# First attention's scores as one product of 96 rows on stacked queries and keys, and its query tiles in the order 0, 3, 1, 2

## Chip, cores and metric

One Trainium2 chip, the program on all 8 of its cores. The time is device microseconds of the slowest core. Four cores share a sequence of the batch; each runs the first layer's attention for the whole sequence and ends with 128 rows of the output.

## What is computed

A decoder block of two layers on x (2 x 512 x 1024), each layer with attention, cross attention, a feed-forward part and a normalisation behind each. The change touches the first layer's attention alone:

```python
qkv = jnp.einsum('btc,oc->bto', x, w_attn)          # 32 heads of 32
q, k = _apply_rope(q, cos, sin), _apply_rope(k, cos, sin)
scores = jnp.einsum('bhqd,bhkd->bhqk', q, k) / sqrt(32)
attn = softmax(where(causal, scores, -inf))
y = einsum('bhqk,bhkd->bhqd', attn, v) + (softmax over 10 prefix keys) @ (prefix values)
out = einsum('btc,oc->bto', y, w_proj)
```

All matrix work is done in pairs of float16 numbers: a value is a high half and a low half (the rest), and a product of two values is three products, high x high, high x low, low x high.

## The kernel before

`stage_attention0` works in eight groups of four heads (128 features). A group is a round of 16 slots, and every engine walks through the same slots in its own order, so that work of three groups overlaps. In the slots of a round TensorE projects queries, keys and values of the coming group, a quarter of a 128-row tile per slot (`project`). GpSimd applies the rotation to queries and keys (`rope`). Twice a round (`QK_AT`, slots 10 and 18) TensorE turns two tiles of them (`turn_qk`, L306), a slot later ScalarE writes the high halves (`qk_hi`, L449) and VectorE the low ones (`qk_lo`, a helper's line, L70, told by its tile qkT_l). They lie with four heads of 32 features one under the other on 128 partitions.

From slot 20 of a round on the scores of its group follow, 16 units of one head and one query tile. A unit's keys reach only to its tile's end: 128, 256, 384 or 512. Tiles come in the order of `ORDER`. Two heads are scored together, every second slot (`scores`, L320): three products of 32 rows for each of the two, which lie on different rows of the array and in two banks. VectorE adds the mask and finds the maximum (`biased_scores`, L521), two units at once; ScalarE takes the exponential a slot after a unit's own (L476). Three slots after its own TensorE turns the unit's probabilities (L330), ScalarE and VectorE split them, and after five slots they meet the values (`attend`, L254 to L256). Behind the last group's projection the slots hold the column sums of the context and the output projection (`context_sums` L377, `project_out` L388 to L390).

SP issues all loads in a fixed order: at given slots a quarter of a group's weights (`load_w`, L216), once VectorE or GpSimd has split the one before it in that buffer (`w_lo`), and a piece of the context or of the output weights (`load_piece`, L223), once `p_done` says that its buffer is free. A wait on SP holds up all that comes behind it. ScalarE takes a context piece up at L459. After the last slot's loads SP issues the four loads of x (L248), which the next stage adds, and waits for them (L207); the stage ends when all engines are through.

Second attention, later in the program, already scores with a product of 96 rows (L1307): its queries are stacked by SP's copies at L1256.

Of the kernel before, what the change touches and what calls it, by code (L numbers as in the profile page):

```python
# [17 lines left out]
F16 = mybir.dt.float16  # L18
# [14 lines left out]
G = 4  # L33
# [45 lines left out]
def stage_attention0(nc, m, d):  # L79
    with ExitStack() as ctx:  # L80
# [5 lines left out]
        UNITS, WINS = NG * ROUND, NG * TT  # L86
        START = ROUND + G
        SLOTS = START + UNITS + 3 * G
        ORDER = (3, 0, 2, 1)
        EXP, TURN, LOW, ATTEND = 1, 3, 4, 5  # L90

        LIN, SC, PT, OB = m.ps[0:2], m.ps[2:4], m.ps[4:6], m.ps[6:8]
# [3 lines left out]
        w_h, w_l = sb("w_h", [P, 2, KT, QKV], F16), sb("w_l", [P, 2, KT, QKV], F16)  # L96
        pre = sb("pre", [P, KT, NPRE], F32)
        pre_p = sb("pre_p", [P, KT, 2, NPRE], F16)
        qkT_h, qkT_l = sb("qkT_h", [P, 2, 2, T], F16), sb("qkT_l", [P, 2, 2, T], F16)
        v_h, v_l = sb("v_h", [P, 3, TT, P], F16), sb("v_l", [P, 3, TT, P], F16)  # L100
        qk = sb("qk", [P, 2, 2 * P], F32)
        t1, t2 = sb("t1", [P, 2 * P], F32), sb("t2", [P, 2 * P], F32)
# [13 lines left out]
        apT_h, apT_l = sb("apT_h", [GP, TT, P], F16), sb("apT_l", [GP, TT, P], F16)  # L116
        y, ya = sb("y", [P, 2, P], F32), sb("ya", [P, P], F32)

        STAGING = 2
        p_st = (m.xo[:, :], m.xoT[:, :, :].rearrange("p k t -> p (k t)"))  # L120
        x_st = m.s1[:, 0:KT // 2, :].rearrange("p i (k t) -> p i k t", k=KT)
# [9 lines left out]
        ak_step, ak_hi, ak_done, av_turned, avz_hi, avz_done = (sem(n) for n in ("ak_step", "ak_hi", "ak_done", "av_turned", "avz_hi", "avz_done"))  # L131
        rope_part, rope_done = sem("rope_part"), sem("rope_done")
        qkt_ready, qkt_hi, qkt_lo = sem("qkt_ready"), sem("qkt_hi"), sem("qkt_lo")
        s_ready, waited, biased, exp_done = sem("s_ready"), sem("waited"), sem("biased"), sem("exp_done")
        pt_ready, pt_hi, pt_lo, av_done = sem("pt_ready"), sem("pt_hi"), sem("pt_lo"), sem("av_done")
        as_ready, as_max, as_sub, as_exp, as_sum = (sem(f"as_{n}") for n in ("ready", "max", "sub", "exp", "sum"))
# [70 lines left out]
        with nc.Block() as block:  # L207
            @block.sync
            def _(sp):
                def load_w(lg, n):  # L210

                    if lg in (1, 2):
                        sp.wait_ge(w_first, 4 * (lg - 1) + n + 1)
                    elif lg:
                        sp.wait_ge(w_lo, 4 * (lg - 3) + n + 1)
                    sp.dma_start(w_st[:, n * WK:(n + 1) * WK, :], d["w_attn"][lg, :, n * WK:(n + 1) * WK, :])\  # L216
                        .then_inc(w_in[n], 16)

                def load_piece(n):
                    if n >= STAGING:  # L220
                        sp.wait_ge(p_done, n - STAGING + 1)
                    src = d["ctx_rows"][:, n, :] if n < KT else d["w_proj"][:, n - KT, :]
                    sp.dma_start(p_st[n % STAGING], src).then_inc(p_in[n % STAGING], 16)  # L223
                for n, (t, k) in enumerate(XT):
                    if n < 4:
                        load_w(0, n)
                    sp.dma_start(x_at(n), d["xT"][:, t, k, :]).then_inc(xT_in[n], 16)
                for dst, src in ((m.ident, d["c_ident"]), (bias, d["c_mask"]), (bm, d["c_bm"])):
                    sp.dma_start(dst[:, :], src).then_inc(const_in, 16)
                sp.dma_start(pre[:, :, :], d["preT"]).then_inc(const_in, 16)  # L230
                sp.dma_start(cos[:, :, :, :], d["c_cos"]).then_inc(const_in, 16)
                sp.dma_start(sin[:, :, :, :], d["c_sin"]).then_inc(const_in, 16)
                sp.dma_start(gate[:, :], d["L0_attn_gating"].partition_broadcast(P)).then_inc(const_in, 16)
                for dst, src in ((m.q1_scale, d["L0_xattn_x1_scale"]), (m.q1_zp, d["L0_xattn_x1_zp"]),
                                 (m.q2_scale, d["L0_xattn_x2_scale"]), (m.q2_zp, d["L0_xattn_x2_zp"])):
                    sp.dma_start(dst[:, :], src.partition_broadcast(P)).then_inc(q_in, 16)
                for n in range(4):
                    load_w(1, n)
                for n in range(STAGING):
                    load_piece(n)  # L240
                for s in range(SLOTS):
                    lg = s // ROUND + 2
                    if s % ROUND in w_at(s) and lg < NG:
                        load_w(lg, w_at(s).index(s % ROUND))
                    if s in PREP_AT and PREP_AT[s] + STAGING < PIECES:
                        load_piece(PREP_AT[s] + STAGING)
                for t in range(TT):
                    sp.dma_start(m.x[:, t, :], d["x"][t * P:(t + 1) * P, :]).then_inc(x_in, 16)  # L248
                sp.wait_ge(x_in, 16 * TT)

            @block.tensor
            def _(pe):
# [56 lines left out]
                def scores(u):  # L309

                    w, n = u // G, key_len(u)
                    g = w // TT
                    q = slice(tile_of(w) * P, (tile_of(w) + 1) * P)
                    if u % ROUND == 0:
                        pe.wait_ge(qkt_lo, 2 * (g + 1))
                    wait(pe, biased, u)
                    for p in range(3):
                        for j in (u % G, u % G + 1):
                            rows = slice(j * HD, (j + 1) * HD)
                            mm = pe.matmul(SC[j % 2][:, 0:n], (qkT_l if p == 2 else qkT_h)[rows, g % 2, 0, q],  # L320
                                           (qkT_l if p == 1 else qkT_h)[rows, g % 2, 1, 0:n],
                                           start=(p == 0), stop=(p == 2), tile_position=(j * HD, 0))
                            if p == 2:
                                mm.then_inc(s_ready, 1)

                def turn_probs(u):
                    pe.wait_ge(exp_done, u + 1)
# [18 lines left out]
                def prefix_scores(g):  # L346
# [8 lines left out]
                    pe.wait_ge(ak_done, g + 1)  # L355
                    for i in range(TT):
                        q = slice(ORDER[i] * P, (ORDER[i] + 1) * P)
                        mm = three(LIN[0][:, i * GP:(i + 1) * GP], qkT_h[:, g % 2, 0, q], qkT_l[:, g % 2, 0, q],
                                   akz_h[:, g % 2, :], akz_l[:, g % 2, :], True, True)
                    mm.then_inc(as_ready, 1)  # L360

# [39 lines left out]

                for s in range(SLOTS):
                    j, at, lg = s % G, s % ROUND, lg_of(s)
                    if j % 2 == 0 and (u := unit(s, 0)) is not None:
                        scores(u)
                    if (u := unit(s, TURN)) is not None:
                        turn_probs(u)
# [24 lines left out]
            def _(act):  # L432
# [13 lines left out]

                def qk_hi(lg, n):
                    act.wait_ge(qkt_ready, 2 * lg + n + 1)
                    act.activation(qkT_h[:, lg % 2, :, n * 2 * P:(n + 1) * 2 * P], LIN[1][:, :].rearrange("p (z t) -> p z t", z=2),  # L449
                                   ACT.Copy).then_inc(qkt_hi, 1)  # L450

                def piece(n):
# [56 lines left out]
            def _(dve):  # L509
# [52 lines left out]
                def qk_lo(lg, n):  # L562
                    dve.wait_ge(qkt_hi, 2 * lg + n + 1)
                    at = slice(n * 2 * P, (n + 1) * 2 * P)
                    split_lo(dve, qkT_l[:, lg % 2, :, at], LIN[1][:, :].rearrange("p (z t) -> p z t", z=2), 1.0,
                             qkT_h[:, lg % 2, :, at]).then_inc(qkt_lo, 1)

                def piece(n):
                    rows = p_st[n % STAGING]
# [30 lines left out]
                for s in range(SLOTS):  # L600
                    j, at, lg = s % G, s % ROUND, lg_of(s)
                    if (u := unit(s, LOW)) is not None:
                        n = key_len(u)
                        dve.wait_ge(pt_hi, u + 1)
                        split_lo(dve, pT_l[:, u % 4, 0:n], PT[u % 2][:, 0:n], 1.0, pT_h[:, u % 4, 0:n]).then_inc(pt_lo, 1)
                    if j % 2 == 0 and (u := unit(s, 0)) is not None:
                        biased_scores(u)
                        biased_scores(u + 1)
                    if j == 1 and (w := window(s, 2)) is not None:
                        normalise(w)  # L610
                    for g, t in finished(s - 1):
# [1248 lines left out]
```

## Time and profile before

| | |
|---|---|
| median of 3 runs | 648.11 us (645.32 to 656.61) |
| the profiled execution's own time | 646.84 us |
| its span (slowest core, core 7) | 645.1 us |
| spans of the other cores | 628.4 to 644.6 us |
| TensorE busy | 554.8 us (86%) |
| VectorE, ScalarE, GpSimd busy | 447.5, 338.2, 270.5 us |
| first attention | from the start to about 327 us |

Busy time of TensorE counts a product from its start to its modelled end, and products overlap. What one costs is the step from its start to the next one's start where nothing is waited for. A row of the timeline has the start, the time covered, the engine, the line, the operation, what is written and read, the shape, and how many it merges; in brackets how long the engine had been idle and what ended that. SPq is SP's DMA queue: its rows are issues, and a transfer lands later.

### The profile page before, as it was taken

The page shows a single profiled execution, that of the slowest core. Times are in us where ns is not written, and L with a number is a line of the kernel's source. Part 1 is how long each engine was busy: PE and PEld are TensorE (multiplying, and loading weights), DVE is VectorE, ACT ScalarE, POOL GpSimd, SP SyncE. Part 2 cuts the span into 40 slices and gives each one's busy share as a digit, 9 for nine tenths or more (in the row PEclk, how much of TensorE's full clock was granted, in tenths as well). Part 3 has the DMA queues.
Part 4 walks back from the last instruction along what each step waited for, and adds up shares of the span by engine and source line. Part 5 has one row for each costly group of instructions (what it writes and reads, how often), then busy time and mean ns, then how long its engine had stood idle before and what let it go on. Part 6 is the DMA issues. An engine that isn't in the chain of part 4 may idle for free. (4 is left out here: it accounts for less than half of the span.)

```text
span 645.1 us, 13632 instructions; the slowest of 8 cores (628.4 to 645.1 us)
## 1 busy us (share of the span) xinstructions
PE 554.8 (86%) x5128; PEld 355.8 (55%) x5128; DVE 447.5 (69%) x1079; ACT 338.2 (52%) x790; POOL 270.5 (42%) x316
## 2 busy tenths in 40 slices
PE   3769999999999999999988879999987988788642
PEld 1335666666666666666533435555885665785220
DVE  3556868787778687868556887888336887785554
ACT  4346676676767675657416322113135985656030
POOL 0365646566647464230009751223315871225120
PEclk9888999999999999999979879999989999689965
DMA  8842313121322500000025350000058870558300
GB/s 241 237 148 83 116 50 116 50 83 58 107 60 72 201 2 2 3 1 2 1 109 193 123 227 35 2 1 2 1 205 279 218 279 26 237 196 187 76 0 33
DMA packets 17073, 65.46 MB, mean 101 GB/s; under 512 B 4080, under 2 KB 5488, under 8 KB 15472
## 3 DMA queue, kind: packets, MB, share of 16 engines
q1 hardware_dynamic: 16464, 61.19, 28.7%
q0 software_dynamic: 544, 3.41, 2.6%
q8 instruction: 41, 0.67, 0.4%
q14 instruction: 24, 0.20, 0.1%
HBM read 66.42 MB, written 0.52 MB: 104 GB/s over the span
## 5 line engine op out<-in xcount | busy, mean ns | idle before, releaser
L279 PE MATMUL bank<-a_w_h,xT 128*128 128x384 f16 x512 | 149.5, 337 | 15.7 <-DVE a_w_l L70 10.0
L482 ACT ACTIVATE a_probsT_h<-bank 128x512 f16<-128x512 f32 (+3 forms) x128 | 55.8, 436 | 62.3 <-PE bank L330 61.6
L279 PE MATMUL bank<-a_w_l,xT 128*128 128x384 f16 x256 | 86.2, 337 | 0.0
L279 PEld LDWEIGHTS bank<-a_w_h,xT 128*128 128x128 f16 x512 | 52.4, 102 | 48.8 <-DVE a_w_l L70 11.8
L476 ACT ACTIVATE a_probs<-a_probs,a_nmax 128x512 f32<-128x512 f32 (+3 forms) x128 | 72.1, 563 | 8.5 <-DVE a_nmax L521 8.1
L521 DVE CUSTOM_DVE_ANT_0 a_probs<-bank,a_bias 128x512 f32<-128x512 f32 (+3 forms) x128 | 57.3, 483 | 21.8 <-PE bank L320 20.4
L656 POOL TENSOR_TENSOR a_t<-a_qk,a_cos 128x256 f32<-128x256 f32 x32 | 24.5, 765 | 106.2 <-ACT a_qk L444 86.8
L70 DVE SCALAR_TENSOR_TENSOR a_probsT_l<-bank,a_probsT_h 128x512 f16<-128x512 f32 (+3 forms) x128 | 61.4, 481 | 7.4 <-ACT a_probsT_h L482 6.5
L330 PE MATMUL bank<-ident,a_probs 128*128 128x128 f32 x320 | 60.0, 286 | 1.2 <-DVE a_probsT_l L70 1.2
L330 PEld LDWEIGHTS bank<-ident,a_probs 128*128 128x128 f32 x320 | 36.3, 140 | 19.6 <-ACT a_probs L476 8.6
L254 PE MATMUL bank<-a_v_h,a_probsT_h 128*128 128x32 f16 x320 | 37.6, 178 | 5.5 <-DVE yT_l L70 5.4
L647 POOL TENSOR_TENSOR a_w_l<-a_w_st,a_w_h 128x768 f16<-128x768 f32 x24 | 40.1, 1671 | 2.0
L840 PE MATMUL bank<-de_w_h,xT 128*128 128x512 f16 x128 | 39.4, 379 | 0.0
L255 PE MATMUL bank<-a_v_l,a_probsT_h 128*128 128x32 f16 x320 | 37.0, 176 | 0.0
L256 PE MATMUL bank<-a_v_h,a_probsT_l 128*128 128x32 f16 x320 | 37.0, 176 | 0.0
L737 POOL TENSOR_TENSOR de_rstd<-de_ve,de_half 128x1 f32<-128x1 f32 x12 | 6.6, 550 | 70.5 <-DVE de_ve L718 70.5
L254 PEld LDWEIGHTS bank<-a_v_h,a_probsT_h 128*128 128x128 f16 x320 | 29.6, 100 | 8.9 <-DVE yT_l L70 8.5
L840 PE MATMUL bank<-s,yT_h 128*128 128x512 f16 x100 | 30.9, 392 | 3.8 <-DVE de_sums L1066 2.0
L279 PEld LDWEIGHTS bank<-a_w_l,xT 128*128 128x128 f16 x256 | 25.5, 100 | 10.2 <-issue 1.5
L660 POOL TENSOR_TENSOR a_t<-a_qk,a_sin 128x128 f32<-128x128 f32 x64 | 30.7, 501 | 0.0
L438 ACT ACTIVATE a_w_h<-a_w_st 128x768 f16<-128x768 f32 x32 | 26.7, 837 | 6.3 <-DMA a_w_st<-in_w_attn 6.3
L255 PEld LDWEIGHTS bank<-a_v_l,a_probsT_h 128*128 128x128 f16 x320 | 27.1, 97 | 1.3
(311 smaller groups left out, 1529.3 us busy)
## 6 DMA issues: line engine op xcount, KB each, us to landing
a_w_st<-in_w_attn SPq DMA_DIRECT2D x32, 384.0 KB, 3.4
de_p_st<-in_w_base SPq DMA_DIRECT2D x8, 512.0 KB, 4.3
s<-in_w_q SPq DMA_DIRECT2D x1, 4096.0 KB, 14.5
l_s<-in_w_xq SPq DMA_DIRECT2D x4, 1024.0 KB, 9.1
l_s<-in_w_o SPq DMA_DIRECT2D x1, 4096.0 KB, 16.7
s<-in_w_xk SPq DMA_DIRECT2D x1, 4096.0 KB, 28.3
l_s<-in_ctxT SPq DMA_DIRECT2D x1, 4096.0 KB, 12.6
l_s<-in_ctx_rows SPq DMA_DIRECT2D x1, 3072.0 KB, 10.8
```

The source lines that it names most:

```text
L70: return eng.scalar_tensor_tensor(out=out, in0=src, scalar=scale, in1=hi, op0=ALU.mult, op1=ALU.subtract)
L254: pe.matmul(out, lh, rh, start=start, stop=False)
L255: pe.matmul(out, lh, rl, start=False, stop=False)
L256: return pe.matmul(out, ll, rh, start=False, stop=stop)
L279: mm = pe.matmul(LIN[i % 2][:, 0:QKV], m.xT[:, i, k, int(p == 2), :], (w_l if p == 1 else w_h)[:, lg % 2, k, :], start=(n == 0), stop=(n = ...
L330: mm = pe.transpose(PT[u % 2][:, c * P:(c + 1) * P], probs[:, u % RING, c * P:(c + 1) * P], m.ident[:, :])
L476: act.activation(probs[:, u % RING, 0:n], probs[:, u % RING, 0:n], ACT.Exp, bias=nmax[:, u % RING:u % RING + 1], scale=-1.0, accum_out=tot ...
L482: act.activation(pT_h[:, u % 4, 0:n], PT[u % 2][:, 0:n], ACT.Copy).then_inc(pt_hi, 1)
L521: dve.tensor_tensor_reduce(probs[:, u % RING, 0:n], SC[u % 2][:, 0:n], bias[:, T - n:T], -1.0, BIG, ALU.add, ALU.min, nmax[:, u % RING:u % ...
L647: pool.tensor_tensor(w_l[:, lg % 2, at, :], w_st[:, at, :], w_h[:, lg % 2, at, :], ALU.subtract).then_inc(w_lo, 1)
L660: pool.tensor_tensor(o2[:, :, :, z * h:(z + 1) * h], src[:, :, :, (1 - z) * h:(2 - z) * h], sn, ALU.mult).then_inc(rope_part, 1)
L840: mm = pe.matmul(bank(n, h)[:, :], lhs(k, int(z == 2)), (rhs_l if z == 1 else rhs_h)[:, k, halves(h)], start=(i == 0), stop=(last and i == ...
```

## The change

The low and high halves of queries and keys go into one tile, qkT, in the order q high, q low, k high, k low. For each half of a group's 512 positions, once its low halves are there, SP copies twelve blocks of it: for each of the four heads, three pairs of 32 rows are put one under the other, (q high, k high), (q high, k low) and (q low, k high). So 96 rows hold one head, and one product over them sums all three products of halves. The copies stand in SP's program a slot after `turn_qk`, ahead of that slot's loads. The stack is double and lies in the memory of m.x, so x is loaded after the last score. Scores are made for one unit in each slot, in alternating banks; VectorE takes one unit in each slot. TensorE waits for the first stack of a group at each window (four heads of a tile), and for the second where the tile is 2 or 3. The order of the tiles is 0, 3, 1, 2 in place of 3, 0, 2, 1.

```diff
-        ORDER = (3, 0, 2, 1)
+        ORDER = (0, 3, 1, 2)
...
-        qkT_h, qkT_l = sb("qkT_h", [P, 2, 2, T], F16), sb("qkT_l", [P, 2, 2, T], F16)
+        qkT = sb("qkT", [P, 2, 4, T], F16)
...
+        stack = m.x[:, :, :].rearrange("p t c -> p (t c)").bitcast(F16).rearrange("p (g j z t) -> p g j z t", g=2, j=G, z=2)
+        STACKS = 3 * G
+        STACK_OF = (slice(0, 4, 2), slice(0, 4, 3), slice(1, 3))
...
+        stacked = [sem(f"stacked{n}") for n in range(2)]
...
+                def stack_qk(g, n):
+
+                    sp.wait_ge(qkt_lo, 2 * g + n + 1)
+                    wait(sp, s_ready, ROUND * (g - 1))
+                    cols = slice(n * 2 * P, (n + 1) * 2 * P)
+                    for j in range(G):
+                        for b, of in enumerate(STACK_OF):
+                            sp.dma_start(stack[b * HD:(b + 1) * HD, g % 2, j, :, cols], qkT[j * HD:(j + 1) * HD, g % 2, of, cols])\
+                                .then_inc(stacked[n], 16)
                 for s in range(SLOTS):
                     lg = s // ROUND + 2
+                    for part in qk_part(s - 1):
+                        stack_qk(*part)
                     if s % ROUND in w_at(s) and lg < NG:
                         load_w(lg, w_at(s).index(s % ROUND))
                     if s in PREP_AT and PREP_AT[s] + STAGING < PIECES:
                         load_piece(PREP_AT[s] + STAGING)
+                sp.wait_ge(s_ready, UNITS)
                 for t in range(TT):
                     sp.dma_start(m.x[:, t, :], d["x"][t * P:(t + 1) * P, :]).then_inc(x_in, 16)
...
-                    if u % ROUND == 0:
-                        pe.wait_ge(qkt_lo, 2 * (g + 1))
-                    wait(pe, biased, u)
-                    for p in range(3):
-                        for j in (u % G, u % G + 1):
-                            rows = slice(j * HD, (j + 1) * HD)
-                            mm = pe.matmul(SC[j % 2][:, 0:n], (qkT_l if p == 2 else qkT_h)[rows, g % 2, 0, q],
-                                           (qkT_l if p == 1 else qkT_h)[rows, g % 2, 1, 0:n],
-                                           start=(p == 0), stop=(p == 2), tile_position=(j * HD, 0))
-                            if p == 2:
-                                mm.then_inc(s_ready, 1)
+                    if u % G == 0:
+                        pe.wait_ge(stacked[0], 16 * STACKS * (g + 1))
+                        if tile_of(w) >= 2:
+                            pe.wait_ge(stacked[1], 16 * STACKS * (g + 1))
+                    wait(pe, biased, u - 1)
+                    pe.matmul(SC[u % 2][:, 0:n], stack[0:3 * HD, g % 2, u % G, 0, q], stack[0:3 * HD, g % 2, u % G, 1, 0:n],
+                              start=True, stop=True).then_inc(s_ready, 1)
...
-                    if j % 2 == 0 and (u := unit(s, 0)) is not None:
+                    if (u := unit(s, 0)) is not None:
                         scores(u)
...
-                    if j % 2 == 0 and (u := unit(s, 0)) is not None:
+                    if (u := unit(s, 0)) is not None:
                         biased_scores(u)
-                        biased_scores(u + 1)
```

The prefix scores, `qk_hi` and `qk_lo` read and write the same halves at their new places in qkT.

## Rows read from the trace of the kernel before

**Rows 1.** Busy time by stretch: length; TensorE, weight loads, VectorE, ScalarE, GpSimd; clock; DMA.

```profile
150.00:175.00 25.00, 24.07 (x282) 15.90 (x281) 20.04 (x61) 17.40 (x50) 16.04 (x18) 1.00 0.22 65
```

**Rows 2.** Timeline, TensorE, around a pair at 512 and a pair at 128 keys.

```profile
158.12 0.33 PE L279 MATMUL bank<-a_w_h,xT 128*128 128x384 f16 x1
158.38 0.39 PE L320 MATMUL bank<-a_qkT_h 32*128 32x512 f16 x2
...
159.13 0.33 PE L330 MATMUL bank<-ident,a_probs 128*128 128x128 f32 x1
...
163.14 0.23 PE L320 MATMUL bank<-a_qkT_h 32*128 32x128 f16 x2
...
163.41 0.33 PE L330 MATMUL bank<-ident,a_probs 128*128 128x128 f32 x1
```

**Rows 3.** Timeline, TensorE, around one 96-row score product of second attention.

```profile
508.82 0.18 PE L1323 MATMUL bank<-l_v_h,l_pT_l 128*128 128x32 f16 x1
508.84 0.38 PE L1307 MATMUL bank<-l_kS,l_qS 96*128 96x512 f16 x1
509.06 0.38 PE L1313 MATMUL bank<-ident,l_probs 128*128 128x128 f32 x2
```

**Rows 4.** Timeline, SP's queue: a small load, and second attention's copies.

```profile
328.25 0.43 SPq L816 DMA_DIRECT2D de_rb<-in_L_ffn_router_b  x1
...
482.87 3.24 SPq L1256 DMA_DIRECT2D l_qS<-l_qT_h  x4
...
485.54 3.05 SPq L1256 DMA_DIRECT2D l_qS<-l_qT_h  x5
```

**Rows 5.** One line's instructions, L1256: from issue to landing.

```profile
DMA to landing us min/median/max: 2.3/8.2/15.2
```

**Rows 6.** Timeline, VectorE, SP and TensorE, where a group's scores begin.

```profile
187.92 0.69 DVE L70 SCALAR_TENSOR_TENSOR a_qkT_l<-bank,a_qkT_h 128x512 f16<-128x512 f32 x1 [1.65 <-ACT a_qkT_h L449]
...
187.11 0.33 SPq L216 DMA_DIRECT2D a_w_st<-in_w_attn  x1
...
198.06 0.23 PE L320 MATMUL bank<-a_qkT_h 32*128 32x128 f16 x2
```

**Rows 7.** Timeline, SP, ScalarE, TensorE and VectorE, at the stage's start.

```profile
33.49 1.73 SPq L216 DMA_DIRECT2D a_w_st<-in_w_attn  x2
...
36.62 0.33 SPq L223 DMA_DIRECT2D xo<-in_ctx_rows  x1
...
49.81 0.33 SPq L223 DMA_DIRECT2D xoT<-in_ctx_rows  x1
...
41.09 1.24 ACT L459 ACTIVATE xo<-xo,q_zp,q_inv 128x1024 f32<-128x1024 f32 x1 [5.78 <-DMA xo<-in_ctx_rows]
...
45.98 1.11 PE L306 MATMUL bank<-ident,a_r 128*128 128x128 f32 x4 [4.26 <-POOL a_r L664]
...
47.76 0.69 DVE L70 SCALAR_TENSOR_TENSOR a_qkT_l<-bank,a_qkT_h 128x512 f16<-128x512 f32 x1 [2.95 <-ACT a_qkT_h L449]
...
58.17 0.23 PE L320 MATMUL bank<-a_qkT_h 32*128 32x128 f16 x2
```

**Rows 8.** Timeline, TensorE, VectorE and SP: last group, stage's end, x.

```profile
291.00 0.39 PE L320 MATMUL bank<-a_qkT_h 32*128 32x512 f16 x2 [1.02 <-DVE a_qkT_l L70]
...
297.90 0.23 PE L320 MATMUL bank<-a_qkT_h 32*128 32x128 f16 x2
...
319.72 0.27 PE L330 MATMUL bank<-ident,a_probs 128*128 128x128 f32 x1
...
325.94 0.29 DVE L70 SCALAR_TENSOR_TENSOR yT_l<-bank,yT_h 128x128 f16<-128x128 f32 x1 [0.88 <-ACT yT_h L497]
...
214.42 2.78 SPq L248 DMA_DIRECT2D x<-in_x  x4
```

**Rows 9.** Waits of SP's queue: engine, line, who ended it, total, times, longest.

```profile
SPq L207 <- DMA x<-in_x: 8.2, 1, 8.2
```

More of the change, by code:

```diff
@@ L357, in prefix_scores @@
                         q = slice(ORDER[i] * P, (ORDER[i] + 1) * P)
-                        mm = three(LIN[0][:, i * GP:(i + 1) * GP], qkT_h[:, g % 2, 0, q], qkT_l[:, g % 2, 0, q],
+                        mm = three(LIN[0][:, i * GP:(i + 1) * GP], qkT[:, g % 2, 0, q], qkT[:, g % 2, 1, q],
                                    akz_h[:, g % 2, :], akz_l[:, g % 2, :], True, True)
@@ L448, in qk_hi @@
                     act.wait_ge(qkt_ready, 2 * lg + n + 1)
-                    act.activation(qkT_h[:, lg % 2, :, n * 2 * P:(n + 1) * 2 * P], LIN[1][:, :].rearrange("p (z t) -> p z t", z=2),
+                    act.activation(qkT[:, lg % 2, 0:4:2, n * 2 * P:(n + 1) * 2 * P], LIN[1][:, :].rearrange("p (z t) -> p z t", z=2),
                                    ACT.Copy).then_inc(qkt_hi, 1)
@@ L564, in qk_lo @@
                     at = slice(n * 2 * P, (n + 1) * 2 * P)
-                    split_lo(dve, qkT_l[:, lg % 2, :, at], LIN[1][:, :].rearrange("p (z t) -> p z t", z=2), 1.0,
-                             qkT_h[:, lg % 2, :, at]).then_inc(qkt_lo, 1)
+                    split_lo(dve, qkT[:, lg % 2, 1:4:2, at], LIN[1][:, :].rearrange("p (z t) -> p z t", z=2), 1.0,
+                             qkT[:, lg % 2, 0:4:2, at]).then_inc(qkt_lo, 1)
                 def piece(n):
```

## The prediction

> **What bounds the kernel now.** I read the stretches of the span first: in the 25 us from 150, in the middle of first attention's groups, TensorE is busy 24.07 us, VectorE 20.04, ScalarE 17.40, GpSimd 16.04 [rows 1]. The reader is to see one engine without slack and three with 5 to 9 us: in these groups a microsecond off TensorE is a microsecond off the span, until something else is late. Then I read TensorE in order of time around the scores, to get start-to-start steps, because the busy time of overlapped products can't be added. Third, the copies that second attention already makes to stack its queries (the nearest relative of the new ones), the queue that issues them, and last the start and the end of the stage, where TensorE does wait.
>
> **Scores on TensorE.** A pair of heads at 512 keys starts at 158.38 and the next work at 159.13, 0.75 us; at 128 keys it is 163.14 to 163.41, 0.27 [rows 2]. The steps at 384 and 256 lie on the line between, 0.59 and 0.43. Ahead of a pair there is a hole: the last projection product starts at 158.12, such a product takes 0.16 to the next one, and the scores start 0.26 later, so 0.10 more [rows 2]. Pairs cost 0.85, 0.69, 0.53 and 0.37 us; a group has two of each, 4.88 us. The new product is the one that second attention runs, 96 rows on 512 columns: it starts 0.02 after the product ahead of it and the next starts 0.22 after it, with no hole on either side [rows 3]. By columns that is 0.22, 0.16, 0.11 and 0.055, four heads of each per group, 2.15 us. Saved 2.73 a group, 21.8 us in eight groups. The last group's start also loses its wait of 1.0 us for the low halves of queries and keys [rows 8], since tile 0 comes first and needs only the first stack. Together 22.8.
>
> **The price: 24 copies a group on SP's queue, and a wait on them.** Each is 32 KB from SBUF to SBUF. The row shows such copies issued one after another: five take 3.05 us, a pitch of 0.62 with the 0.04 between them, and the quickest landed 2.3 us after its issue [rows 4, 5]. The bounds of the pitch are 0.47 (a small load from HBM, 0.43 and the same 0.04) and 0.81 (four copies in 3.24, one of them stalled) [rows 4]. I take 0.62: same kind of copy, same size, nothing in the way; that ours have two runs per row is a reason against going lower. From the low half's end to the landing of the twelfth copy: 11 x 0.62 + 2.3 = 9.1 us.
>
> The Trainium skill, "DMA: Bandwidth & Descriptors", section "Issuing engines are not separate DMA queues", says that the time to initiate a transfer is usually small relative to the transfer itself. The rows say the reverse for these copies, 7.4 us of issuing for twelve against 2.3 to land; by the rule the sum below would come to 627 (the first rival).
>
> *Groups 1 to 6.* The low half of the second part ends at 187.92 + 0.69 = 188.61; SP has just got rid of its weight load (187.11), so it is free [rows 6]. The second stack is needed by the second window of the group, which starts at 198.06 [rows 6], 9.4 us later. In that stretch the new scores take 4 x 0.055 in place of two 512-key pairs, 1.5 less; the new order puts two more attended blocks into it, six small products of 0.025 [rows 3], 0.15 more; and VectorE now has a score step of the odd unit ahead of the low half, some 0.2 less room. That leaves 8.0. TensorE waits 9.1 - 8.0 = 1.1, six times 6.6 us. Behind it on TensorE stands everything, projections of the next group too; VectorE and ScalarE run dry after it. The first stack has more room: its part is turned half a group ahead of its need.
>
> *Start of the stage.* SP's order here is a part of the change: the first twelve copies go ahead of the fourth weight load and of a piece of the context. The third weight load is issued at 33.49 [rows 7], the copies take 33.8 to 41.2, the weight load 0.45, so the piece goes out at 41.7 in place of 36.62 [rows 7], 5.1 late, and lands (an estimate) another 0.6 late behind the load just ahead. ScalarE already waits 5.78 us for this piece (41.09), ahead of the evacuation whose rotated rows TensorE waits 4.26 us for (45.98) [rows 7]. Nothing covers it: plus 5.7.
>
> *Group 0.* SP reaches the second stack only after the next piece, 49.81 + 0.33, 1.7 after the low half's end at 48.45; the second window starts at 58.17, 9.7 after it [rows 7]. The scores in between leave, the first pair a slow one, so I take 7.5 of room. Wait 9.1 + 1.7 - 7.5 = 3.3.
>
> *Group 7.* No projections pad its slots: from 291.00, where the low half has just ended, to 297.90 [rows 8] is 6.9, less 1.5, so 5.4. Wait 3.7.
>
> *The input rows.* Stacks live in the buffer of x, so its load moves from 214 us, where it was hidden, to behind the last score. That unit now sits in the later slot of the last pair, at 319.72 [rows 8], done at 320.0. Before, the four issues took 2.78 us [rows 8], with a piece of the projection ahead of them, and SP then waited 8.2 for x [rows 9]; I take 8.5 from the first issue, near the lower end since nothing is ahead now. The stage then ends at 328.5 in place of VectorE's last step at 326.2 [rows 8]: plus 2.5, at most 4.8 by the whole 11 us.
>
> The other edits are free: VectorE's and ScalarE's steps keep their number and size, and the semaphore sums stay; the cover is their 5 us of slack, and if it went, each late score step of 0.3 to 0.7 us would be TensorE's.
>
> **Sum.** -22.8 + 6.6 + 5.7 + 3.3 + 3.7 + 2.5 = -1.0. The profiled execution took 646.84 us, so 645.8; its time is 1.3 below the median of the runs shown, 648.11.
>
> **Rivals.**
> *The stacks land in time.* SP issues copies as fast as small loads, 0.47. Chain 11 x 0.47 + 2.3 = 7.5: no wait in groups 1 to 6, 1.7 in group 0, 2.1 in group 7, start 3.9, x 2.5; -22.8 + 10.2 = -12.6, 634. If issuing cost nothing at all, the chain would be 2.3 and only x and the 0.6 at the start would stay, -22.8 + 3.1, 627. For it: a load of this stage issues in 0.33 when alone [rows 6]. Against: that is a load from HBM; the five copies, of the very kind, took 0.62 each. The Trainium skill's rule above is this case at its end.
> *The queue is the bound (slower).* Two runs per row and weight loads beside them hold the pitch at 0.81, as in the four copies [rows 4]. Chain 11.2: 6 x 3.2, 5.4, 5.8, start 8.0, x 2.5, together 40.9; +18, 665. Each 0.01 of pitch costs 1.0 us (110 ns in eight chains, 120 at the start); from 0.63 the change costs time, from 0.77 over 2%.
> *VectorE or ScalarE takes over.* With one score step a slot, TensorE may wait on them for half of what it saves; some of that hides under the 1.1 waits, leaving about +7, 653. Against: 5 us of 25 idle [rows 1].
> *No gain.* A 96-row product that empties the array as the 32-row pairs do would keep the holes; rows 3 speak plainly against it.
>
> **From cases to numbers.** Forecast 0.56, with 638 to 656 as its own range (pitch 0.53 to 0.70, x up to 4.8); stacks in time 0.20; queue 0.13; VectorE 0.09; no gain 0.02. A measurement of this kernel tells about 2%, 13 us, from no change, so faster is under 635, slower over 661. Faster has the 0.20 and 0.03 of the forecast's lower edge; slower 0.13 and 0.02; same the rest, 0.62. The range reaches down to 632 and up to 660: below is a tenth (part of the first rival), above the upper part of the queue's.
>
> **What would show it.** Score products of 0.22 and less with no hole ahead; a TensorE wait of about 1 us for the stack's copies at the second window of each group, 3 to 4 in the first and last; copies at 0.62; ScalarE's wait for the context piece near 11 us; the stage ending on x. Wrong it would be if the pitch lay outside 0.53 to 0.70, if ScalarE's wait at the start did not pass on to TensorE, or if the longer idle stretches lowered TensorE's granted clock, which I don't count.

## The result and the profile after

The kernel after took 655.69 us (median of four runs, 653.78 to 700.41), the kernel before beside it 647.19 (645.32 to 656.61): a ratio of 1.011, 95% interval 1.007 to 1.015. The forecast was 1.0 us faster (0.2%); it became 1.1% slower, and the interval leaves no room for a gain. 655.69 lies at the upper edge of the range, 638 to 656. Executions in which the cores of a die were slowed are left out of the comparisons.

The profiled execution after took 656.54 us, 9.7 more than the one before. To place these, I read in both traces, on each core, the start of the first score of a group, VectorE's last yT_l and the first load of the next stage, and took the median over eight cores of each:

| stretch | forecast | measured |
|---|---|---|
| start to the first score | +5.7 | +5.9 |
| group 0 | -2.7 + 3.3 = +0.6 | +2.6 |
| groups 1 to 6, to the last group's first score | -16.4 + 6.6 - 1.0 = -10.8 | -7.8 |
| group 7, to VectorE's last yT_l | -2.7 + 3.7 = +1.0 | +5.4 |
| x, to the next stage's first load | +2.5 | +2.3 |
| all behind it | 0 | +0.5 |
| sum | -1.0 | +8.9 |

Start and x came as forecast. The 9.9 us between forecast and result lie in the groups, the largest part of it in the last one.

The page after (line, engine, operation, tiles, shape, count; busy time and mean ns; idle time ahead and what ended it), the score products:

```profile
span 654.8 us, 13348 instructions; the slowest of 8 cores (641.2 to 654.8 us)
...
L336 PE MATMUL bank<-x 96*128 96x128 f16 (+3 forms) x128 | 39.2, 306 | 13.4 <-issue 13.4
```

All of TensorE's new waits in the scores are in the last column: 13.4 us ahead of eight products, one for each group. The page calls the releaser "issue"; it is the landing of the copies: each of these products starts 0.09 us behind the landing of the twelfth copy of its stack (in group 4 at 202.94, the landing at 202.85).

TensorE in order of time, core 4, in a middle group and in group 7:

```profile
193.64 0.33 PE L296 MATMUL bank<-a_w_h,xT 128*128 128x384 f16 x1
193.80 0.22 PE L336 MATMUL bank<-x 96*128 96x128 f16 x1
193.86 0.50 PE L343 MATMUL bank<-ident,a_probs 128*128 128x128 f32 x3
...
202.94 0.38 PE L336 MATMUL bank<-x 96*128 96x512 f16 x1 [0.88 <-issue]
203.16 0.27 PE L343 MATMUL bank<-ident,a_probs 128*128 128x128 f32 x1
...
204.31 0.33 PE L296 MATMUL bank<-a_w_h,xT 128*128 128x384 f16 x1
204.47 0.38 PE L336 MATMUL bank<-x 96*128 96x512 f16 x1
204.69 0.27 PE L343 MATMUL bank<-ident,a_probs 128*128 128x128 f32 x1
...
301.49 0.58 PE L336 MATMUL bank<-x 96*128 96x512 f16 x1 [3.32 <-issue]
```

The new scores start 0.16 behind a projection product, which is that product's own time, and cost 0.22 at 512 keys and 0.06 at 128: no hole on either side, as [rows 3] had it for second attention and unlike [rows 2]. The wait at the second window is 0.88 here, in group 7 3.32.

SP's queue on the same core, then its copies from issue to landing, ScalarE's wait at the start, and TensorE's behind it:

```profile
35.87 8.09 SPq L253 DMA_DIRECT2D x<-a_qkT  x12
...
44.63 0.43 SPq L228 DMA_DIRECT2D xo<-in_ctx_rows  x1
...
193.92 7.64 SPq L253 DMA_DIRECT2D x<-a_qkT  x12
...
324.30 2.44 SPq L265 DMA_DIRECT2D x<-in_x  x4
...
336.04 0.33 SPq L826 DMA_DIRECT2D de_active<-in_L_ffn_active  x1
```

```profile
DMA to landing us min/median/max: 1.8/1.9/5.0
```

```profile
49.27 1.24 ACT L472 ACTIVATE xo<-xo,q_zp,q_inv 128x1024 f32<-128x1024 f32 x1 [11.96 <-DMA xo<-in_ctx_rows]
```

```profile
PE bank L323 <- POOL a_r L676: 10.4, 1, 10.4
```

Twelve copies in 7.64 are a pitch of 0.64, against 0.62 forecast from [rows 4]; they land after 1.9 and not 2.3. On this core the second stacks, which are waited for, have pitches of 0.64 to 0.70; some of the first stacks, which have room, up to 0.77. ScalarE waits 11.96 for the piece that SP issues at 44.63 behind the copies, and TensorE 10.4 where it waited 4.26 [rows 7].

What the table can't explain is seen in the stretches of the span: length, busy time (and count) of TensorE, weight loads, VectorE, ScalarE, GpSimd, then the granted clock, the DMA share and GB/s:

```profile
150.00:175.00 25.00, 22.35 (x252) 15.97 (x251) 18.65 (x64) 17.39 (x53) 14.42 (x22) 1.00 0.30 79
46.40:60.00 13.60, 5.84 (x32) 3.58 (x33) 4.38 (x9) 5.91 (x11) 7.84 (x10) 0.50 0.54 171
66.90:70.30 3.40, 2.92 (x9) 1.47 (x10) 1.19 (x4) 1.49 (x5) 1.46 (x3) 0.50 0.44 118
...
291.00:299.00 8.00, 5.61 (x76) 4.00 (x73) 6.21 (x25) 5.85 (x21) 0.00 (x0) 1.00 0.18 40
299.00:306.00 7.00, 4.51 (x20) 2.03 (x21) 2.12 (x7) 1.51 (x6) 0.00 (x0) 0.51 0.07 14
```

Behind the wait of group 0 (66.90) and in and behind that of group 7 (299.00) the granted clock is 0.50: 1.2 in place of 2.4 GHz. In group 7 this is so on all eight cores, from some 7 to 10 us behind the group's first score; before, no core left full clock in those windows. (At the stage's start the clock is at half in both kernels; it stays so until 60 here on core 4, until 54 before on core 7.)

The middle groups show a second thing. TensorE's waits on core 4 between 90 and 285 us (line, releaser; total us, times, longest):

```profile
PE bank L336 <- issue: 6.4, 6, 1.5
PE bank L413 <- DVE a_y L550: 3.9, 5, 0.8
PE bank L309 <- ACT a_v_h L458: 3.3, 6, 0.7
PE bank L365 <- ACT a_v_h L458: 2.8, 6, 0.5
```

Behind the wait for copies TensorE waits again, 0.8 us in each of five groups, for VectorE's a_y, which it is to turn; the kernel before had no such wait there. The waits for ScalarE's a_v_h (the high half of the values) are new too, but they stay at 6 to 7 us where the round is at its shortest (with a semaphore for each head, and with the three edits together, below), so they are not what these rounds lose.

### The profile page after: what moved, and what is told of

Same layout as the page of the kernel before. It is cut to its first block and busy times, and to the rows that moved or that the text cites. A ratio compares the mean times of both kernels' runs of the same rounds, so it can differ in the third digit from the quotient of the medians.

```text
span 654.8 us, 13348 instructions; the slowest of 8 cores (641.2 to 654.8 us)
## 1 busy us (share of the span) xinstructions
PE 530.4 (81%) x4872; PEld 355.4 (54%) x4872; DVE 446.1 (68%) x1079; ACT 336.5 (51%) x790; POOL 270.2 (41%) x316
## 5 line engine op out<-in xcount | busy, mean ns | idle before, releaser
L296 PE MATMUL bank<-a_w_h,xT 128*128 128x384 f16 x512 | 151.8, 342 | 16.3 <-DVE a_w_l L70 9.4
L534 DVE CUSTOM_DVE_ANT_0 a_probs<-bank,a_bias 128x128 f32<-128x128 f32 (+3 forms) x128 | 62.1, 485 | 48.9 <-PE bank L343 27.4
L296 PE MATMUL bank<-a_w_l,xT 128*128 128x384 f16 x256 | 87.6, 342 | 0.0
L495 ACT ACTIVATE a_probsT_h<-bank 128x128 f16<-128x128 f32 (+3 forms) x128 | 55.4, 433 | 55.5 <-PE bank L343 55.5
L489 ACT ACTIVATE a_probs<-a_probs,a_nmax 128x128 f32<-128x128 f32 (+3 forms) x128 | 71.9, 562 | 11.7 <-DVE a_nmax L534 11.0
L70 DVE SCALAR_TENSOR_TENSOR a_probsT_l<-bank,a_probsT_h 128x128 f16<-128x128 f32 (+3 forms) x128 | 61.5, 481 | 2.5 <-ACT a_probsT_h L495 1.5
L343 PE MATMUL bank<-ident,a_probs 128*128 128x128 f32 x320 | 56.5, 274 | 1.3 <-DVE a_probsT_l L70 1.2
L336 PE MATMUL bank<-x 96*128 96x128 f16 (+3 forms) x128 | 39.2, 306 | 13.4 <-issue 13.4
L343 PEld LDWEIGHTS bank<-ident,a_probs 128*128 128x128 f32 x320 | 39.3, 142 | 9.1 <-issue 2.5
L852 PE MATMUL bank<-s,yT_h 128*128 128x512 f16 x100 | 32.5, 409 | 8.5 <-PEq L65 5.2
L271 PE MATMUL bank<-a_v_h,a_probsT_h 128*128 128x32 f16 x320 | 37.4, 177 | 0.9 <-DVE yT_l L70 0.8
L296 PEld LDWEIGHTS bank<-a_w_l,xT 128*128 128x128 f16 x256 | 25.9, 101 | 10.9 <-issue 2.4
```

Source lines behind the costliest of these rows:

```text
L70: return eng.scalar_tensor_tensor(out=out, in0=src, scalar=scale, in1=hi, op0=ALU.mult, op1=ALU.subtract)
L271: pe.matmul(out, lh, rh, start=start, stop=False)
L296: mm = pe.matmul(LIN[i % 2][:, 0:QKV], m.xT[:, i, k, int(p == 2), :], (w_l if p == 1 else w_h)[:, lg % 2, k, :], start=(n == 0), stop=(n = ...
L336: pe.matmul(SC[u % 2][:, 0:n], stack[0:3 * HD, g % 2, u % G, 0, q], stack[0:3 * HD, g % 2, u % G, 1, 0:n], start=True, stop=True).then_inc ...
L343: mm = pe.transpose(PT[u % 2][:, c * P:(c + 1) * P], probs[:, u % RING, c * P:(c + 1) * P], m.ident[:, :])
L489: act.activation(probs[:, u % RING, 0:n], probs[:, u % RING, 0:n], ACT.Exp, bias=nmax[:, u % RING:u % RING + 1], scale=-1.0, accum_out=tot ...
```

## The experiments

The forecast's own theory was that the change is its sum: 2.7 us of scores won per group, a wait for the second stack lost. Its rivals were a slower queue, VectorE or ScalarE taking over, and transfers that slow the compute. Each edit is against the kernel after, unless said otherwise; "round" is the time between two groups' first scores in the middle groups, 34.85 before and 33.2 to 33.9 after. Times of cores are medians over eight.

**A semaphore for each head.** TensorE waits for the three copies of the head that it scores, not for all twelve.

```diff
-        stacked = [sem(f"stacked{n}") for n in range(2)]
+        stacked = [[sem(f"stacked{n}_{j}") for j in range(G)] for n in range(2)]
...
-                    if u % G == 0:
-                        pe.wait_ge(stacked[0], 16 * STACKS * (g + 1))
-                        if tile_of(w) >= 2:
-                            pe.wait_ge(stacked[1], 16 * STACKS * (g + 1))
+                    if w % TT < 2:
+                        pe.wait_ge(stacked[w % TT][u % G], 16 * 3 * (g + 1))
```

> The changed kernel with a semaphore for each head's three copies: a score product waits for its own head's copies, not for all twelve. Theory (the twelfth copy is what TensorE waits for, and the clock that is granted falls behind the waits of 3 us and more in the first and the last group): a head's third copy lands 2 x 0.64 + 1.9 = 3.2 us after the low half, against 8 us of room, so the waits of 1.2 us in groups 1 to 6, 3.9 in group 0 and 3.5 in group 7 are gone, and with them the stretches of half clock there, worth some 3 us each. About 20 us faster than the changed kernel, 635; rounds of 32.3 us. Rival (VectorE or ScalarE is as close a bound, the waits only hide it): the rounds stay at 33 us or more, and the gain is under 8 us.

638.04 us in the profiled execution, 634.72 and 637.32 in two more. The waits of groups 1 to 6 are gone and the round is 31.84: the gain is 3.0 us a round, a little more than the 2.73 forecast, and neither VectorE nor ScalarE takes it. (TensorE now waits for ScalarE's a_v_h, 6.2 us between 90 and 265 on core 1, but 0.9 in place of 4.1 for VectorE's yT_l.) Against after, the last group's first score comes 14.9 sooner and the end 17.0. Yet group 7 itself, from first score to VectorE's last yT_l, takes 37.8 with its wait for the copies gone, against 35.2 before the change. TensorE's waits in it on core 1 (line, releaser; total us, times, longest):

```profile
PE bank L411 <- DVE a_y L548: 2.3, 2, 1.2
PE bank L341 <- DVE a_probsT_l L70: 1.0, 2, 0.6
PE bank L377 <- DVE a_avz_l L70: 1.0, 1, 1.0
PE bank L388 <- DVE a_apT_l L70: 0.8, 1, 0.8
PE bank L388 <- DVE a_qkT L70: 0.4, 1, 0.4
```

and in the kernel after on core 4:

```profile
PE bank L336 <- issue: 3.3, 1, 3.3
PE bank L413 <- DVE a_y L550: 2.3, 2, 1.2
PE bank L343 <- DVE a_probsT_l L70: 1.0, 2, 0.6
PE bank L379 <- DVE a_avz_l L70: 1.0, 1, 1.0
PE bank L390 <- DVE a_qkT L70: 0.4, 1, 0.4
```

Here VectorE does take over: TensorE waits for its results 5.5 us in this stretch, 4.7 where the copies are waited for too, and 2.7 before. What grew is the wait for a_y (1.1) and those for a_avz (1.0) and a_qkT (0.4), which were not there; a_apT is as it was. On cores 1 and 3, where the half clock in it is as short as before (2.3 and 1.4 us, 1.8 to 2.6 before), the group takes 36.3, so that here the new scores do not win time: 2.8 more of waits stand against the 1.6 that their products save.

**The first stacks elsewhere in SP's order.** The first one after the fourth weight load and two context pieces, the second ahead of a later piece.

```diff
-                    for part in qk_part(s - 1):
-                        stack_qk(*part)
+                    if s >= ROUND:
+                        for part in qk_part(s - 1):
+                            if part != (0, 1):
+                                stack_qk(*part)
...
+                    if s == ROUND + 1:
+                        stack_qk(0, 1)
...
+                    if s == 13:
+                        stack_qk(0, 0)
```

> The changed kernel with another order on SP's queue in the first round alone: the first twelve copies come behind the fourth weight load and two context pieces, the second twelve ahead of the third piece. Theory (the context piece that goes out late at the start holds up ScalarE, and through it TensorE, by 5.9 us): the first scores start at 48 us again instead of 54, ScalarE's wait for the piece falls from 12 us to 6, group 0's wait loses 1.7 us; 7 to 8 us faster than the changed kernel, 648. Rival (the start is covered by work that follows, as TensorE has slack until 60 us): the first scores start at 48, but the second group no earlier than now, and the time stays at 655.

644.46 us profiled. SP's queue at the start, and TensorE's wait there, core 4:

```profile
38.62 0.33 SPq L228 DMA_DIRECT2D xo<-in_ctx_rows  x1
40.48 0.33 SPq L228 DMA_DIRECT2D xoT<-in_ctx_rows  x1
40.85 7.77 SPq L253 DMA_DIRECT2D x<-a_qkT  x12
```

```profile
PE bank L329 <- POOL a_r L682: 4.2, 1, 4.2
```

The wait is back at the 4.2 of before [rows 7] and the first score comes 6.3 sooner: the start's price was the place of the copies in the queue, all of it. Group 0 gives 2.1 more, and the end comes 9.3 sooner.

**The gain without the copies.** Copies for group 0 alone; all groups are scored on group 0's stack, so the later groups' scores are other numbers, of the same shapes.

```diff
+                    if g:
+                        return
...
-                        pe.wait_ge(stacked[0], 16 * STACKS * (g + 1))
+                        pe.wait_ge(stacked[0], 16 * STACKS)
...
-                    pe.matmul(SC[u % 2][:, 0:n], stack[0:3 * HD, g % 2, u % G, 0, q], stack[0:3 * HD, g % 2, u % G, 1, 0:n],
+                    pe.matmul(SC[u % 2][:, 0:n], stack[0:3 * HD, 0, u % G, 0, q], stack[0:3 * HD, 0, u % G, 1, 0:n],
```

> The changed kernel with copies for group 0 alone; all later groups score with group 0's stack (so they compute other scores). What is left of the change is the cheaper score product, without queue or waits from group 1 on; the start and the load of x stay as changed. Theory: rounds of 34.85 - 2.7 = 32.1 to 32.3 us, group 7 without its wait and its half clock; 14 us faster than the changed kernel, 642. Rival (VectorE or ScalarE takes over): rounds of 33 us and more, time 650.

638.77 us profiled, rounds of 31.82, the same as with the copies running and waited for by head. So the transfers do not slow the compute: all that they cost in a round is the wait.

**The copies without the gain.** Scores in pairs and the order of tiles as before, the copies and the late x as after; TensorE passes the copies' semaphores in the group's last window.

```diff
-        ORDER = (0, 3, 1, 2)
+        ORDER = (3, 0, 2, 1)
...
+                    if u % ROUND == 0:
+                        pe.wait_ge(qkt_lo, 2 * (g + 1))
+                    if u % ROUND == 3 * G:
...
+                    for p in range(3):
+                        for j in (u % G, u % G + 1):
```

> The copies and the late load of x alone: scores as before (three products of 32 rows, pairs, tiles 3, 0, 2, 1), nothing reads the stacks; TensorE passes their semaphores in the last window of a group, long after they have landed. Theory: only SP's order costs, 5.9 us at the start and the load of x at the end; rounds stay at 34.85 us; 8 us slower than before, 655. Rival (the copies also cost in the groups, by the engines' share of the memory or by weights that come late): rounds of 35.5 us and more, 660.

652.8 to 657.3 us. The first score comes 6.1 later than before, as after; the rounds are 34.85 and group 7 takes 35.2, both as before. The late x costs nothing here on seven of the eight cores: the next stage begins 6.8 later, no more than VectorE's last yT_l. So x is late in the kernel after only together with the new scores, whose last unit is scored a slot later and has a shorter tail behind it: 7.6 us from the last score to the last yT_l, 9.1 before. It is not the order of the tiles: the new scores in the old order have 6.6, the old scores in the new order 9.9 (both kernels follow below).

**TensorE kept busy in the two long waits.** Sixteen products of 512 columns into the bank that the next score overwrites, ahead of the wait in groups 0 and 7.

```diff
+                    if u % ROUND == G and g in (0, NG - 1):
+                        wait(pe, biased, u - 1)
+                        for _ in range(16):
+                            pe.matmul(SC[u % 2][:, :], qkT[:, g % 2, 0, 0:P], qkT[:, g % 2, 2, :], start=True, stop=True)
```

> The changed kernel with 16 products of 512 columns on TensorE ahead of its wait for the second stack, in groups 0 and 7 only; they go into the bank that the next scores overwrite, and take 3.5 us at full clock, about the wait itself. Nothing is earlier for it: what changes is that TensorE is busy while it waits. Theory (the half clock behind these two waits is a price of its own, since TensorE stood idle before it): no half clock after the wait in either group, round 0 and the last group shorter by some 3 us each, 6 us faster than the changed kernel, 650. Rival (the clock has another cause, or what follows the wait is not limited by TensorE): the same time or 1 to 2 us slower, 656.

650.52 us, 1.006 of before (0.999 to 1.013), against 1.011 (1.007 to 1.015) for the kernel after; the intervals overlap, so it is the groups in the traces that show the gain. The stretches of group 7 on core 7, before, in and behind the fill:

```profile
285.60:293.00 7.40, 5.84 (x82) 4.22 (x79) 6.14 (x23) 5.27 (x19) 0.00 (x0) 1.00 0.17 38
293.00:296.20 3.20, 3.20 (x16) 1.46 (x15) 1.26 (x5) 1.20 (x6) 0.00 (x0) 1.00 0.19 44
296.20:300.00 3.80, 3.56 (x33) 2.08 (x31) 1.94 (x8) 1.51 (x5) 0.00 (x0) 1.00 0.00 0
```

The second window starts no sooner, but the clock stays full, on all eight cores. Group 7 takes 38.7 in place of 40.3, group 0 0.9 less. Work that is thrown away made the two groups 2.5 us faster: that much of the loss is the fall of the clock in and behind a wait, not the wait.

**The order of the tiles that the kernel had before, on the new scores.**

```diff
-        ORDER = (0, 3, 1, 2)
+        ORDER = (3, 0, 2, 1)
```

> The changed kernel with the tiles in the order 3, 0, 2, 1 as before, so a group's first scores need both stacks. Theory (the twelfth copy is what is waited for): the wait stands at a group's first score and is 9 us in every group, rounds of 41 us instead of 33.4, with a fall of the clock behind each: 655 + 8 x 7.5 = 715. Rival (the stacks land early, the waits of 1.2 us are for something else on TensorE's way): within 5 us of the changed kernel.

720.74 us in a single execution; rounds of 42.6, 43.5 in group 1. TensorE in order of time on core 1, at a group's first score:

```profile
148.95 0.58 PE L336 MATMUL bank<-x 96*128 96x512 f16 x1 [8.77 <-issue]
```

The chain of twelve copies stands bare in front of the first score, 9 us, as the forecast's 9.1 had it, and each round has a stretch of 7 to 10 us at half clock. The order 0, 3, 1, 2 is what hides all but 1 to 1.7 us of it.

**Half of x sooner.** The first two tiles of x lie in the stack that the last group does not use.

```diff
-                sp.wait_ge(s_ready, UNITS)
                 for t in range(TT):
+                    sp.wait_ge(s_ready, UNITS - (0 if t >= TT // 2 else ROUND))
```

> The changed kernel with the first two tiles of x loaded after group 6's last score. Theory (the stage ends on x, 2.3 us behind VectorE's last step, at a rate of 1.4 us a tile behind a first landing of some 4 to 5 us): the last landing comes 2 us earlier, and the stage ends with it or with VectorE, 2 us earlier than in the changed kernel, counted from the last score. Rival (the stage ends on the compute engines anyway): no change.

x is all there 5.3 sooner than after and the next stage begins 3.2 sooner, now 1.2 behind VectorE's last yT_l, as before the change. At the end of the program the median of the cores shows 0.3 of it in this one execution, at 650.84 us.

**The order alone, on the kernel before.** Pair scores, no copies.

```diff
-        ORDER = (3, 0, 2, 1)
+        ORDER = (0, 3, 1, 2)
```

> The order of the query tiles alone: the kernel before, pair scores and no copies, with the tiles of a group in the order 0, 3, 1, 2. Group 7 took 35.2 us from its first score to VectorE's last yT_l before, 40.3 us after (median of the cores), and still 37.8 us with a semaphore for each head, where the wait for the copies is gone; there TensorE waits 5.5 us in this stretch on core 1, 2.7 us before. Theory 1 (the new waits come from a TensorE that is faster than VectorE's prefix chain; the order is free): group 7 stays at 35.2 us, give or take 0.6, TensorE's waits in it at 2.9 us, and the whole time within 2 us of before. Theory 2 (the waits come with the order: the last tile has three key blocks and not two, and the prefix chain meets a short tile first): group 7 takes 37 to 39 us, with waits of 4.5 to 6 us, and the whole time is 2 to 4 us longer. In both the first score and the rounds of 34.85 us stay as they were.

0.999 of before (0.995 to 1.003). Neither theory fits group 7 whole: it takes 37.9 as the second had it, but TensorE's waits in it are 2.4, as the first had it. So the waits for VectorE in the kernels with the new scores come with the faster scores, not with the order. The stretches around the last group's first score on core 3 (first score at 288.5) and on core 7 (286.0):

```profile
284.50:291.50 7.00, 6.39 (x47) 4.54 (x46) 5.04 (x19) 3.65 (x12) 0.91 (x2) 0.50 0.00 0
```

```profile
282.00:289.00 7.00, 5.96 (x74) 4.10 (x74) 6.17 (x24) 4.47 (x16) 1.84 (x4) 1.00 0.00 0
```

Core 3 is at half clock there and needs 38.6 for the group, core 7 is not and needs 35.7. Six of the eight cores are like core 3. So the order has a price in the last group, and it is the clock's: the order itself costs 0.4. In the whole time, known to 0.4% here, it does not show.

**Heads, start and x together.** The three edits above in one kernel, run twice.

> The changed kernel with a semaphore for each head's copies, SP's first round in the other order, and the first two tiles of x loaded after group 6's last score instead of group 7's (their half of the stacks is free by then). Theory: the three prices add up and go, 17 us for the waits, 6 for the start, 1 for x: 632, some 2.5% faster than before. Rival (the start is covered once the waits are gone, since TensorE then waits elsewhere): no faster than with the semaphores alone, 638.

> A semaphore for each head, the first stack three slots sooner and the second ahead of a weight piece, and the first two tiles of x under the scores, all three, for an interval. Each taken alone against the kernel after: heads -17.0 at the end, the start -6.3 at the first score, x -3.2 at the dense stage's first load. If they add, with group 0's wait counted once: some -25 against 655.7, so 629 to 632, and the lowest run seen so far was 625.67, 3% below before. The rival, that the dense stage gives part of it back, expects 636 to 640.

The first set gave 625.67 at its lowest and no interval. The second gave 629.0 us, 0.969 of before (0.963 to 0.974): 3.1% faster than the kernel before, and so some 4% faster than the one after (0.969 against 1.011). The middle of the stage on core 4:

```profile
150.00:175.00 25.00, 24.08 (x270) 17.58 (x268) 20.46 (x64) 19.29 (x55) 16.19 (x22) 1.00 0.42 114
```

and TensorE's waits between 80 and 265 us:

```profile
PE bank L315 <- ACT a_v_h L462: 4.0, 6, 0.7
PE bank L369 <- ACT a_v_h L462: 2.8, 6, 0.5
PE bank L277 <- DVE yT_l L70: 1.6, 6, 0.8
```

The waits for a_y went with the waits for copies; on five of the other cores one of 0.6 or 0.7 is left. TensorE is without slack again as in [rows 1], with rounds of 31.83 and no wait for copies in any group. The first score comes 1.6 sooner than before the change, the next stage 19.9 sooner. Group 7 still takes 37.7: 36.3 on the three cores with some 2 us at half clock, 39.5 and 39.6 on the two with 11.3. That prices a microsecond at half clock in this group at (39.5 - 36.3) / (11.3 - 1.9) = 0.34.

**The same with the order 0, 3, 2, 1.**

```diff
-        ORDER = (0, 3, 1, 2)
+        ORDER = (0, 3, 2, 1)
```

> The same kernel with the tiles in the order 0, 3, 2, 1, so that the last tile has two key blocks as before the change. If the last tile's length sets the tail, group 7 takes 1 to 2 us less than with 0, 3, 1, 2 (37.7 us there), most of it behind the last score (7.6 us there), and the end comes as much earlier. If VectorE's prefix chain sets it, group 7 stays at 37.7 us and the time is the same within 1 us.

628.78 us, 0.969 of before (0.964 to 0.974), the same time. From the last score to the last yT_l it takes 6.6 in place of 7.6, so the last tile's length is worth the 1 us expected there, and it sets the tail; but the way from the group's first score to its last became 0.7 longer (30.8 against 30.1), and group 7 stays at 37.4. The length of the group is not set by the last tile.

## Why the prediction was wrong

Point by point, by its steps:

- **Scores on TensorE**: right in kind and a little small. No hole, 0.22 and 0.06 a product, 3.0 us a round with the wait gone (31.84 against 34.85), 2.73 forecast. But that holds for rounds with projection in them. In group 7 the score products themselves went from 4.1 to 2.5 us, 1.6 won. (The four steps of the new product as given add up to 2.18 a group, not 2.15.)
- **The price of the copies**: pitch 0.64 to 0.70 against 0.62, landing 1.9 against 2.3, the chain 8.9 to 9.5 us on core 4 against 9.1. The two errors cancel in part. The Trainium skill ("DMA: Bandwidth & Descriptors", "Issuing engines are not separate DMA queues") has the time to initiate a transfer as usually small relative to the transfer. For one of these copies the trace has an issue of 0.60 us and a landing 1.9 after its start, a third; in a row of twelve the issues add up to 7.6, and that is what the end of the first rival, 627, left out.
- **The waits**: the first score of the second window starts later than its step would have it by 1.1, 1.7, 1.6, 1.1, 1.0 and 1.0 in groups 1 to 6 (forecast 1.1 each), by 3.4 in group 7 (3.7), and by 4.6 in group 0 (3.3, 1.3 too small). (The terms of the room in groups 1 to 6, as given, come to 7.9 and not 8.0, so to a wait of 1.2 and to 7.2 in six; 7.4 were measured.)
- **What a wait brings with it**: here the forecast failed. It took a round as its scores won and its wait lost, with the rest free under 5 us of slack. In groups 1 to 6, by the medians of each round, 18.3 us of scores were won and 7.4 of waits lost, which makes -10.9; the rounds became 9.0 shorter (7.8 in the table above). In five of them a wait of 0.8 for a_y follows, of which some 0.4 a group is net (rounds of 33.33 and 33.19 with waits of 1.07 and 0.96, 31.84 without), since waits for other operands shrink. Another 1.0, in the mean over the cores, is single longer rounds: on two of the eight cores one round each took 36.0 and 36.1, with 3.4 us at half clock in it. And the 1.0 us wait ahead of the last group's first score did go, but the round in front of it became only 3.1 shorter with the semaphores for each head, like the others.
- **Group 7**, the term that failed most, +1.0 forecast and +5.4 measured. By the medians from its first score to the last yT_l, 35.2 before and 40.3 after: TensorE's waits grew from 2.7 to 7.9, of which 3.3 are the copies and 1.9 VectorE's chain; the scores won 1.6; 5.2 - 1.6 leaves 1.5 of the 5.1. That fits the clock: 7.9 us at half speed against 2.1, and the fill, which removes 6.5 of them, wins 1.6. The forecast took the group as if TensorE's time were the group's time, and credited it the full 2.73; it had itself noted that no projection pads these slots, but only for the room of the copies. What TensorE wins there, it spends waiting for VectorE.
- **Group 0**: +0.6 forecast, +2.6 measured. The wait was 1.3 larger, and the clock behind it cost 0.9 by the fill. The twelve copies land 10.7 us behind the low half on core 4, as the forecast's 9.1 + 1.7 has it, so it is the room of 7.5 that was too large.
- **Order**: costed at 0.15 a group. Right for the rounds (34.83 with the order alone), wrong for the last group, where it alone costs 2.7, all but 0.4 of it by the clock.
- **Start** (5.7 against 5.9, undone by moving the copies) was right in mechanism and size. **x** (2.5 against 2.3; its own ends, 328.5 and 326.2, make 2.3) was right in mechanism, and in size by luck: from the last score VectorE's last yT_l took 7.6 us where the forecast has 6.5, and x landed after 9.7 where it has 8.8.

The miss of 9.9 us is then, by groups: group 7 4.4 (VectorE's new waits 1.9, the clock 1.5, scores 1.1 less, the copies' wait 0.4 smaller: 4.1, and 0.3 by which medians of times and of differences part), groups 1 to 6 3.0 (what follows a wait 1.9, longer single rounds 1.0, waits 0.8 larger in sum, 1.0 not saved, against 1.9 more of scores), group 0 2.0, the rest 0.5. The forecast's last line named one of the causes as the one "which I don't count": longer idle stretches lower the granted clock. The fill shows 2.5 us to be that (1.6 in group 7, 0.9 in group 0). The largest part, 3.8, is waits for other engines, which are not as far when TensorE catches up behind a wait, or when the projection is gone in the last round. That these waits end with VectorE is shown; that a faster VectorE would give them back was not tried.

Of the rivals, "the queue is the bound" fell with pitches of 0.64 to 0.70 in the stacks that are waited for, "the stacks land in time" with the waits. "VectorE or ScalarE takes over" fell for the rounds by the semaphore for each head, and came true in the last group, and for 0.8 us behind each wait.

## What to carry to other kernels

When data reaches an engine through a chain of copies, wait for the piece that the next product reads, not for the set: the same copies, products and order went from 1.1% slower than before to 3.1% faster by that, a better place in the queue and half of x loaded sooner. Cost a change in the last round of a pipeline by itself, since the work that padded its slots is gone and other engines are late there. And count a long wait of TensorE as the wait plus the slow stretch behind it. The trace of before does not tell how near a stretch is to losing the clock: the windows that fell to half here stood at 1.00 in it.

## What the hardware showed that was not expected

- Work that is thrown away can pay: sixteen 512-column products in the last group's wait, 3.3 us long on core 4, kept the granted clock at 2.4 GHz on all cores there and won 1.6 us in that group.
- The clock can fall without any new wait: with the order alone six of eight cores ran around the last group's first score at 1.2 GHz, though TensorE's waits in the group were 2.4 us against 2.7. Two cores of the same execution stayed at 2.4 GHz. What tips it was not settled.
- Copies within SBUF of 32 KB issue on SP every 0.64 to 0.77 us and land in 1.9 (median), and 192 of them beside the weight loads did not slow TensorE's rounds (31.84 with them, 31.82 without).
